# A graph kernel's attention sums: looked-up groups spread over the steps and read from the lookup buffers

**Trace summary.** The page is one execution under the profiler, slowest core; times in us unless marked ns, Lnnn a source line. Parts: engine busy times, 40 slices in busy tenths (PEclk is TensorE's granted clock), DMA queues, the critical chain, the costliest instruction groups (busy, mean ns, idle before and its releaser), DMA issues. The chain is left out here.

```text
span 5976.9 us, 106928 instructions
## 1 busy us (share of the span) xinstructions
PE 3510.4 (59%) x29332; PEld 3116.9 (52%) x29332; DVE 3585.0 (60%) x10991; ACT 1533.5 (26%) x3908; POOL 4126.6 (69%) x4416
## 2 busy tenths in 40 slices
PE   4666266566364444455565678788865864445556
PEld 2555256555354333444554577777754753344444
DVE  4499477799574244444554677778878952223335
ACT  0377001477100020000001455555540140000004
POOL 6677677377677746777776577777776447777772
PEclk8655588755596565555556899999987985555557
DMA  5588488588586536677772566667654722222221
GB/s 162 159 242 242 132 244 242 154 243 241 160 248 192 158 112 152 168 174 183 190 192 50 154 202 202 202 203 208 208 141 119 205 82 53 53 53 53 53 53 37
DMA packets 564739, 944.42 MB, mean 158 GB/s; under 512 B 122022, under 2 KB 226111, under 8 KB 563599
## 3 DMA queue, kind: packets, MB, share of 16 engines
q0 software_dynamic: 140576, 316.92, 22.0%
q1 hardware_dynamic: 263779, 403.40, 20.8%
q10 hardware_dynamic: 159840, 217.27, 13.1%
HBM read 703.64 MB, written 235.53 MB: 157 GB/s over the span
## 5 line engine op out<-in xcount | busy, mean ns | idle before, releaser
L256 POOL DMA_INDIRECT s_rows<-rel_tab,src_v x832 | 824.3, 991 | 272.4 <-issue 214.2
L256 POOL DMA_INDIRECT stash<-gat_tab,src_g x784 | 752.6, 960 | 253.6 <-issue 218.9
L256 POOL DMA_INDIRECT gcn_rows<-gcn_tab,src_g x784 | 747.9, 954 | 248.1 <-issue 228.6
L256 POOL DMA_INDIRECT ggn_rows<-ggn_tab,src_g x784 | 741.9, 946 | 248.3 <-issue 248.0
L256 POOL DMA_INDIRECT stash<-in_x,src_g x736 | 711.8, 967 | 250.7 <-issue 203.3
L1623 PE MATMUL e_psb<-tmp,e_oh 128*128 x3328 | 552.8, 329 | 494.5 <-DVE e_oh L1591 422.6
L1623 PEld LDWEIGHTS e_psb<-tmp,e_oh 128*128 128x128 f32 x3328 | 500.1, 233 | 547.5 <-issue 547.2
L2139 PE MATMUL gcn_pso<-gcn_rows,gcn_oh 128*128 x1952 | 495.7, 434 | 485.8 <-SPq L969 384.2
L1969 PE MATMUL ggn_pso<-ggn_rows,ggn_oh 128*128 x1952 | 477.1, 422 | 479.4 <-SPq L969 472.5
L1969 PEld LDWEIGHTS ggn_pso<-ggn_rows,ggn_oh 128*128 128x128 f32 x1952 | 411.9, 312 | 545.1 <-issue 545.1
L2139 PEld LDWEIGHTS gcn_pso<-gcn_rows,gcn_oh 128*128 128x128 f32 x1952 | 426.8, 322 | 511.1 <-issue 511.1
(11 more groups left out here) (507 smaller groups left out, 8136.9 us busy)
## 6 DMA issues: line engine op xcount, KB each, us to landing
edge_v<-stash SPq DMA_DIRECT2D x392, 256.0 KB, 3.2
g_lo_rows<-lo_rows ACTq DMA_DIRECT2D x392, 256.0 KB
e_values<-edge_v SPq DMA_DIRECT2D x392, 256.0 KB
oh_dram<-tmp ACTq DMA_DIRECT2D x208, 256.0 KB
s_oh<-oh_dram SPq DMA_DIRECT2D x208, 256.0 KB
edge_v<-acc SPq DMA_DIRECT2D x208, 256.0 KB, 2.7
r_values<-edge_v SPq DMA_DIRECT2D x208, 256.0 KB, 3.0
tmp<-drel_rows ACTq DMA_DIRECT2D x208, 128.0 KB
```

What stands on the lines that cost most here:

```text
L256: pool.indirect_dma_start(rows[:, t, :], None, tab[:, :], bass.IndirectOffsetOnAxis(ap=edges[:, t:t + 1], axis=0)).then_inc(s_land, 16)
```

**Starting point.**

| | us |
|---|---|
| median of 3 runs | 5979.17 |
| profiled execution, its own time | 5978.73 |
| its span | 5976.9 |
| busy: PE / DVE / ACT / POOL | 3510.4 / 3585.0 / 1533.5 / 4126.6 |
| mean granted clock of TensorE | 0.697 of full speed |
| VectorE begins the final weights after the sums, layer 0 | 1109.06 |
| the same, layer 1 | 2190.33 |

**Computes.**

```python
def _gat_conv(h, src, dst, W, a_src, a_dst, bias):
    g = h @ W
    s = (g * a_src).sum(-1)
    d = (g * a_dst).sum(-1)
    e = jax.nn.leaky_relu(s[src] + d[dst], NEG_SLOPE)
    m = jax.ops.segment_max(e, dst, num_segments=N)
    m = jnp.where(jnp.isfinite(m), m, 0.0)
    ex = jnp.exp(e - m[dst])
    z = jax.ops.segment_sum(ex, dst, num_segments=N)
    alpha = ex / z[dst]
    out = jax.ops.segment_sum(g[src] * alpha[:, None], dst, num_segments=N)
    return out + bias
for l in range(L):
    h = _gat_conv(h, src_sl, dst_sl, lyr_W[l], att_src[l], att_dst[l], lyr_bias[l])
```

**Modification.** In each sums stage the groups that are looked up there are no longer the last ones but are spread evenly: the j-th is group 4 + j*180//70 in layer 0 (4, 6, 9, ... 181) and 4 + j*180//110 in layer 1 (4, 5, 7, ... 182). The others are looked up in the earlier stages as before, in that order and in the same number. A group looked up in the sums stage is not stored and loaded; VectorE multiplies it straight out of its `stash` buffer, and POOL refills a buffer once VectorE has multiplied the group seven lookups back. The pacing by matmuls is gone. Loads bring only the kept groups, up to four ahead.

```diff
 KEPT = ((KEPT_PREP, 115, 126), (0, 76, 86))
+LEAD_IN, LEAD_OUT = 4, 12
+LIVE = tuple([LEAD_IN + j * (GROUPS - LEAD_IN - LEAD_OUT) // (GROUPS - k[2]) for j in range(GROUPS - k[2])] for k in KEPT)
+KEPT_ORDER = tuple([g for g in range(GROUPS) if g not in live] for live in LIVE)
...
-            first = KEPT[l][2]
-            live = GROUPS - first
-
-            def added(j):
-
-                return GT * (j * (ITERS - 28) // live)
+            live, kept = LIVE[l], KEPT_ORDER[l]
...
                     def _(pool):
-                        keep_gathers(pool, gat_src(l), first, live, k_land, k_st, s_o, added)
+                        for j, g in enumerate(live):
+                            k = j % KEEP
+                            if j >= KEEP:
+                                pool.wait_ge(s_wv, live[j - KEEP] + 1)
+                            pool.sem_inc(s_turn, 1)
+                            gather_group(pool, stash[:, k, :, :], gat_src(l), src_g[:, g * GT:(g + 1) * GT], s_land[k])
...
                     def _(sp):
-                        def bring(g):
-                            if g >= LOADED:
-                                sp.wait_ge(s_wv, g + 1 - LOADED)
-                            if g >= first:
-                                sp.wait_ge(k_st[(g - first) % KEEP], ((g - first) // KEEP + 1) * 16)
-                            sp.dma_start(vr[:, g % LOADED, :, :], edge_v[g * P:(g + 1) * P, :].rearrange("p (t d) -> p t d", d=D)).then_inc(s_val[g % LOADED], 16)
-
-                        c = 0
-                        for j in range(live):
-                            while c < min(3 * j + LOADED, first + j - 2):
-                                bring(c)
-                                c += 1
-                            keep_store(sp, first + j, j // KEEP, j % KEEP, k_land, k_st)
-                        for g in range(c, GROUPS):
-                            bring(g)
+                        for c, g in enumerate(kept):
+                            if c >= LOADED:
+                                sp.wait_ge(s_wv, kept[c - LOADED] + 1)
+                            sp.dma_start(vr[:, c % LOADED, :, :], edge_v[g * P:(g + 1) * P, :].rearrange("p (t d) -> p t d", d=D)).then_inc(s_val[c % LOADED], 16)
...
                             if n < GROUPS:
-                                dve.wait_ge(s_val[k % LOADED], i * (WSLOTS // LOADED * 16) + (k // LOADED + 1) * 16)
+                                if n in live:
+                                    j = live.index(n)
+                                    dve.wait_ge(s_land[j % KEEP], (j // KEEP + 1) * (16 * GT))
+                                    values = stash[:, j % KEEP, :, :]
+                                else:
+                                    c = kept.index(n)
+                                    dve.wait_ge(s_val[c % LOADED], c // LOADED * 16 + 16)
+                                    values = vr[:, c % LOADED, :, :]
```

More of the change, by code:

```diff
@@ L256, in gather_group, with keep_gathers @@
                 pool.indirect_dma_start(rows[:, t, :], None, tab[:, :], bass.IndirectOffsetOnAxis(ap=edges[:, t:t + 1], axis=0)).then_inc(s_land, 16)
-        def keep_gathers(pool, tab, first, n, s_land, s_st, s_pace=None, pace=None):
-            for j in range(n):
+        def keep_gathers(pool, tab, groups, s_land, s_st, s_pace=None, pace=None):
+            for j, g in enumerate(groups):
                 r, k = j // KEEP, j % KEEP
@@ L266, in keep_gathers @@
                 pool.sem_inc(s_turn, 1)
-                gather_group(pool, stash[:, k, :, :], tab, src_g[:, (first + j) * GT:(first + j + 1) * GT], s_land[k])
+                gather_group(pool, stash[:, k, :, :], tab, src_g[:, g * GT:(g + 1) * GT], s_land[k])
         def keep_store(sp, g, r, k, s_land, s_st):
@@ L271, in keep_store, with keep_rows @@
             sp.dma_start(edge_v[g * P:(g + 1) * P, :], stash[:, k, :, :].rearrange("p t d -> p (t d)")).then_inc(s_st[k], 16)
-        def keep_rows(sp, first, n, s_land, s_st):
-            for j in range(n):
-                keep_store(sp, first + j, j // KEEP, j % KEEP, s_land, s_st)
+        def keep_rows(sp, groups, s_land, s_st):
+            n = len(groups)
+            for j, g in enumerate(groups):
+                keep_store(sp, g, j // KEEP, j % KEEP, s_land, s_st)
             for k in range(min(n, KEEP)):
@@ L333, in _, with kept, edges_of @@
                 def _(sp):
-                    def kept(g):
-                        keep_store(sp, g, g // KEEP, g % KEEP, k_land, k_st)
-                    def edges_of(g):
+                    def kept(j):
+                        keep_store(sp, KEPT_ORDER[0][j], j // KEEP, j % KEEP, k_land, k_st)
+                    def edges_of(j):
+                        g = KEPT_ORDER[0][j]
                         with nc.allow_non_contiguous_dma(reason="edge numbers across partitions"):
-                            sp.dma_start(early[:, g, :], A["src"][g * GE:(g + 1) * GE].rearrange("(t p) -> p t", p=P)).then_inc(k_idx[g], 16)
+                            sp.dma_start(early[:, j, :], A["src"][g * GE:(g + 1) * GE].rearrange("(t p) -> p t", p=P)).then_inc(k_idx[j], 16)
                     for g in range(EARLY):
@@ L620, in _ @@
                     bring_x()
-                    keep_rows(sp, KEPT_FIRST, KEPT_PREP - KEPT_FIRST, k_land, k_st)
+                    keep_rows(sp, KEPT_ORDER[0][KEPT_FIRST:KEPT_PREP], k_land, k_st)
                     sp.wait_ge(s_bk, 1)
@@ L640, in _ @@
                     g.iota(pid_i[:, :], pattern=[[0, 2]], base=0, channel_multiplier=1).then_inc(s_io, 1)
-                    keep_gathers(pool, A["x"], KEPT_FIRST, KEPT_PREP - KEPT_FIRST, k_land, k_st)
+                    keep_gathers(pool, A["x"], KEPT_ORDER[0][KEPT_FIRST:KEPT_PREP], k_land, k_st)
                 @block.tensor
@@ L1046, in _ @@
                         pool.wait_ge(s_pid, 2)
-                        keep_gathers(pool, gat_src(l), first, last - first, k_land, k_st, s_c, lookups)
+                        keep_gathers(pool, gat_src(l), KEPT_ORDER[l][first:last], k_land, k_st, s_c, lookups)
                     @block.scalar
@@ L1081, in _ @@
                     def _(sp):
-                        keep_rows(sp, first, last - first, k_land, k_st)
+                        keep_rows(sp, KEPT_ORDER[l][first:last], k_land, k_st)
                     @block.vector
@@ L1237, in _ @@
                         if kept is not None:
-                            keep_rows(sp, kept[1], kept[2] - kept[1], k_land, k_st)
+                            keep_rows(sp, kept[1], k_land, k_st)
                         sp.wait_ge(s_d, 4 * 16 * heads)
@@ L1245, in _ @@
                         if kept is not None:
-                            keep_gathers(pool, kept[0], kept[1], kept[2] - kept[1], k_land, k_st)
+                            keep_gathers(pool, kept[0], kept[1], k_land, k_st)
                     @block.tensor
@@ L1543, in gat_sums @@
                 HALF = TILES // 2
-                k_land, k_st = keep_sems(st, f"e{l}")
+                s_land = [top.enter_context(nc.semaphore(f"e{l}_landed{k}")) for k in range(KEEP)]
                 s_fixed = sem(st, f"e{l}_weights_in_psum")
@@ L1589, in step @@
                                 w_p = ps_w[:, n * GT // HALF, n * GT % HALF:n * GT % HALF + GT]
-                                v.tensor_tensor(wv4[:, k, :, 0:D], vr[:, k % LOADED, :, :], w_p.unsqueeze(2).to_broadcast([P, GT, D]), ALU.mult)
+                                v.tensor_tensor(wv4[:, k, :, 0:D], values, w_p.unsqueeze(2).to_broadcast([P, GT, D]), ALU.mult)
                             v.tensor_tensor(oh[:, k % RING, :, :], iota_p.unsqueeze(1).to_broadcast([P, GT, P]),
@@ L2770, in build @@
         gat_logits(0)
-        segment_softmax("g0_sm", gx[:, 0:1, :], 1, gx[:, 1, :], None, (gat_src(0), KEPT[0][1], KEPT[0][2]))
+        segment_softmax("g0_sm", gx[:, 0:1, :], 1, gx[:, 1, :], None, (gat_src(0), KEPT_ORDER[0][KEPT[0][1]:KEPT[0][2]]))
         gat_sums(0)
@@ L2774, in build @@
         gat_logits(1)
-        segment_softmax("g1_sm", gx[:, 0:1, :], 1, gx[:, 1, :], None, (gat_src(1), KEPT[1][1], KEPT[1][2]))
+        segment_softmax("g1_sm", gx[:, 0:1, :], 1, gx[:, 1, :], None, (gat_src(1), KEPT_ORDER[1][KEPT[1][1]:KEPT[1][2]]))
         gat_sums(1)
```

**Outcome.** About level: a run takes 0.3% more time than it did.

The changed kernel takes 5995.91 us (median of 13 runs, 5983.56 to 6006.23) beside 5977.34 us before (13 runs, 5969.33 to 5982.54): a ratio of 1.003, with a 95% interval of 1.0021 to 1.0038. It is slower by 18 us, 13 to 23 us by the interval, and the profiled spans differ by 17.2 us (5994.1 against 5976.9). The memory traffic fell from 944.42 to 849.99 MB, and the kernel is not faster for it.

A forecast was written before the change was run, and what follows sets the result against it. POOL's lookups, one every 1.25 us, were taken to pace both sums stages. The first would end at 1109 us as before, the second at 2203 against 2190: 13 us slower, less a little for fewer semaphores, so 5990 us, range 5977 to 6003.

The forecast's parts named there:

- POOL paces both stages and less traffic buys it nothing: Both sums stages: POOL issues a lookup every 1.25 us at either DMA share, so the removed stores and loads save it nothing.
- without the pacing of lookups by matmuls the first stage's lookups end 12 us earlier: First sums stage: POOL loses its old pacing waits, so the last lookup is issued near 1059 instead of 1071 us.
- the first stage comes out even: First sums stage: 1062 + 1 + 46 = 1109 us at its end, as before.
- the second stage ends 13 us later: Second sums stage: 2156 + 1 + 46 = 2203 us at its end, against 2190 before.
- The tail: End of each sums stage: 26 steps follow the last looked-up group at about 1.75 us each, 46 us.
- The rival, that the trip through memory holds the stages and not POOL: Both sums stages would shrink by tens of microseconds, to 5945 us in all; a faster kernel was given 0.08.
- TensorE at half clock in the second tail: End of the second sums stage: 2.1 us a step would add 9 us, to 6001 us; no chance of its own.
- landing: End of each sums stage: the last lookup lands about 3 us after its start.

**Why the prediction was right.**

Forecast was a slowdown of 13 us, to 5990 us in a range of 5977 to 6003; measured were 5995.91 us against 5977.34, 18 us. The main cause of the slowdown is where the last looked-up group stands. POOL issues a lookup every 1.25 us and paces both stages, so it ends at a time that the change hardly moves, but for 12.5 us that it gains in the first stage from a pacing that was taken out. Behind the last lookup the new order leaves 26 of the 208 steps in the first stage and 25 in the second, where the old one left 12, and they take about 1.7 us each. In the second stage 48.8 us pass between the last lookup and the final weights (VectorE's next work after the sums), against 35.3 before. That is about 20.6 us more by the order and 7 us less by the direct reading: with the order alone changed 55.8 us passed, and with the reading alone 28.2. (Direct reading takes the values out of the lookup buffers, without the trip through memory, a store and a load.) With the groups spread twelve steps further than in the change it was 27.8 us and the kernel ran at 0.9946 of the time before; with them twelve steps less far, 69.4 us and 1.0103.

- **That POOL paces both stages and less traffic buys it nothing: right.** Its count stays at 41 lookups in 50 us in the first stage and 40 in the second, while the DMA share falls from 0.85 to 0.48 and from 0.51 to 0.34. VectorE's 248.1 us of waits for loads in the second stage became 239.1 us of waits for lookups: in the main the same wait under another name.
- **That without the pacing of lookups by matmuls the first stage's lookups end 12 us earlier: right.** 1058.3 against 1070.8 us. With its pacing alone taken out the kernel before shows 1059.7 us and ran at 0.9986 of its time, so 11 us of the gain are the pacing's and not the traffic's.
- **That the first stage comes out even: right.** Final weights at 1109.17 us against 1109.06, the 12.5 us gained by POOL and 12.6 us lost behind it cancelling; 1109 was forecast. Nothing ties the two terms to each other: that they are of one size is chance.
- **That the second stage ends 13 us later: low by 3 us.** It ended at 2206.34 us, 2203 was forecast. The tail, the part after the last group has landed, came out 1 us shorter than forecast: 45.7 us, beside 1 us for the group's own multiplication and 46 for 26 steps of 1.75 us; 25 steps follow it in this stage. The term that was missed is the start: the lookups of the second stage began 4.2 us later than before, where no change was assumed. Of this 0.1 us is the end of the first stage, 1.3 us more lie before the second layer's first lookup, and 2.0 us are POOL's gap between the lookups of the softmax stage and those of the sums stage (8.44 us instead of 6.42); the other 0.8 us were not traced. The 1.3 us is no more than the runs differ by at that place (41.0 to 43.1 us from the first layer's final weights to that lookup). The gap is not: it was 7.9 to 8.4 us at the head of both sums stages in all four kernels with the spread order, directly read or through memory, and 6.4 to 6.6 us in all three with the looked-up groups last. It goes with the order of the groups; why is open.
- **The rival, that the trip through memory holds the stages and not POOL,** would have given 5945 us. With the trip kept and the order changed the kernel ran at 1.0053, so the direct reading gives about 14 us in both stages together, a one-time trip at the end of each, and not a time for every group.
- **TensorE at half clock in the second tail** did not come: the mean clock there was granted at 0.92, though in the stage's body, at 17 steps in 50 us, it was 0.57. The lower clock reached only 12 us into the tail (0.78 from 2160 to 2166 us, 0.63 from 2166 to 2172, then 1.00). In the first tail it was 1.00, and 26 steps took 47.7 us, as long for a step as the 25 in 45.7 us.

On landing, the Trainium skill, "DMA: Bandwidth & Descriptors", section "Anatomy of one DMA — SWDGE (gpsimd) path", gives a fixed part of about 2.0 us and a part by size; an estimate from it for a lookup's 64 KB is 2.15 us. Counted from the end of POOL's record the trace agrees: the last lookup's record ends at 2158.41 us (2157.47 + 0.94), and VectorE, waiting for it, starts at 2160.61, 2.2 us later. Counted from the record's start it is 3.1 us, which the forecast had put at about 3.

**What to carry to other kernels.**

When a slow producer paces a stage, its last item should be among the last ones consumed: count the steps behind it and price each by the end of the trace (1.7 us here), since spreading items evenly over a stage can leave work there that the old order had done meanwhile. Taking traffic away helps only if the pacing engine's issue rate depends on it, which two windows with different DMA shares tell before anything is built. A producer whose few buffers are read directly has to be spread over the stage, or it stalls once they are full: with seven buffers and the looked-up groups last, POOL stood 182.5 and 113.7 us. The margin left at the end is then a number to try first; here twelve steps of it were worth about 40 us over both stages.

**What the runs showed of the hardware.**

The steps at the end cost about 1.7 us each in stretches with mean granted clocks of 0.92, 0.96 and 1.00. This is the timeline of TensorE in the last steps of the first stage, with the groups spread to the end:

```profile
1085.23 2.06 PE L1624 MATMUL e_psb<-tmp,e_oh 128*128 x16 [1.35 <-DVE e_oh L1592]
1088.59 2.07 PE L1624 MATMUL e_psb<-tmp,e_oh 128*128 x16 [1.30 <-issue]
```

Two steps are 16 records in 2.06 us, and before them TensorE stands for 1.30 us or a little more. The profile puts most of these gaps down to the one-hots (`e_oh`), but they are as long where it shows no cause at all. These are the last one-hot and the last pair of steps of the changed kernel's second stage, from the timelines of VectorE and TensorE:

```profile
2199.17 0.69 DVE L1592 TENSOR_TENSOR e_oh<-e_psi,drel_v 128x512 f32<-128x512 f32 x1 [0.21 <-PE e_psb L1624]
2203.86 2.07 PE L1624 MATMUL e_psb<-tmp,e_oh 128*128 x16 [1.31 <-issue]
```

The one-hot was done 4.0 us before the pair began, and TensorE still stood for 1.31 us. Before each pair the program reads 16 bank and slot numbers into registers; that this fills the gap is argued from the code and was not tested. The gap makes 39% of each step behind the last lookup at the full clock. At the start of the same tail, where the clock was lower, the pairs took longer and the gap was shorter. From 2166 to 2172 us, at a granted clock of 0.63, two pairs came 3.5 us apart with 2.96 us of matmuls each, so 0.9 us more of matmuls cost 0.1 us a pair.

A lookup costs POOL 0.94 us and 0.30 us pass between two, at DMA shares from 0.20 (the second halves of the stages with direct reading alone) to 0.85 (the first stage before).

The same number of matmuls was granted different clocks as their spacing differed. These are a window early in the second stage of the kernel before, and the same 50 us in the changed kernel:

```profile
1650.00:1700.00 50.00, 30.78 (x220) 28.24 (x218) 37.49 (x87) 1.25 (x6) 37.80 (x41) 0.93 0.84 263
...
1650.00:1700.00 50.00, 32.11 (x136) 28.59 (x136) 21.26 (x48) 0.63 (x3) 37.81 (x41) 0.57 0.33 90
```

The kernel before ran early at 0.93 with 27 steps in 50 us and late at 0.50 with 10, while the changed one ran at 0.53 to 0.62 with an even 16 to 17. TensorE's busy time on these matmuls, both stages together, rose from 552.8 to 627.3 us, and it did not delay the end, since POOL set the pace: from the first layer's final weights to the last lookup of the second stage 1048.3 us passed, beside 1045.9 before, though POOL's gap before the stage's first lookup alone was 2.0 us longer.
